# Maxima of two attention heads in the row halves of TensorE, and the inverse's level masks put on its product

## The chip, the cores and the metric

The kernel runs on one core of a Trainium2 chip. The metric is the device time of one execution in microseconds (us), as the median of several runs. The engines are TensorE (PE, with its weight loads as PEld), VectorE (DVE), ScalarE (ACT), GpSimd (POOL) and SyncE (SP), which issues nearly all DMAs.

## The reference, cut to what matters

For x, two sequences of 2048 tokens and 256 columns, normalised to xn, the result is `x + s * silu(f)`. Here s is an RWKV7 layer (four heads of 64, a state per head that each token decays and corrects) and f a causal attention with 16 heads of 16 columns, followed by a mixture of four experts:

```
S = S * dt[:, :, None, :] + sa[..., None] * (kkt * at)[:, :, None, :] + vt[..., None] * kt[:, :, None, :]
y = jnp.einsum('bhvk,bhk->bhv', S, rt)
...
scores = jnp.einsum('bhqd,bhkd->bhqk', q, k) * HD ** (-0.5)
scores = jnp.where(causal[None, None], scores, -jnp.inf)
attn = jax.nn.softmax(scores, axis=-1)
```

A softmax does not depend on what is subtracted from its row before the exponential; the kernel subtracts a maximum that it makes ahead.

## The kernel before, in words

Three phases follow each other: recurrent (0 to 1164 us), attention (to 2086) and expert (to 2838).

**Recurrent.** 16 turns of 128 tokens of both sequences, in chunks of 64; a turn's work is three strands whose pieces are interleaved by hand (`give_way`): front (mixes, projections, norms of the next tokens; the last turn has none), back (products of the chunk, its triangular inverse, the chunks' states), tail (output norm, W_o). The inverse of a unit triangular 64 x 64 matrix is built in five levels: PE multiplies `inv` with the level's part of the matrix (z, `pairwise(4, ...)`; all of these matmuls stand at L435), ACT copies z to `zz` (L645), PE multiplies zz with both factors (`inverse_step`), DVE adds the products to `inv` and `invT` (L885, L886). The level's part is `lj`, which DVE makes ahead from the matrix `am[:, :, 0, :]` and a table of masks `lev` (L860 for the first level, in two halves inside `base`; L880 for the others). `s_lj` tells PE that lj is there.

**Attention.** `ITS` = 8 iterations (four heads of one sequence each) of 40 steps: `STEPS` lists for each of four query blocks of 512 (qc) its 4, 8, 12 or 16 key tiles of 128. In a step, for step g+1, PE makes the transposed scores in two halves of two heads (`scores`, L1168; q and k are split in bf16 parts, stacked to 96 rows, with two more rows for the negative maximum; masks on the diagonal, L1171), ACT takes their exponential (L1231), and PE makes the weighted sums of step g with four heads in the four column tiles (`sums`, L1187). When a query block ends, ACT copies the sums out (`keep_out`, L1221). The maxima that go into the two rows are made ahead, from the untransposed scores: `max_entries` lists units (one bank of PSUM each: one head of 384 or 512 keys, two of 256, four of 128), `maxima` makes them on PE (L1147, mask L1151) into a ring of three banks (`RING`), and DVE reduces each with one instruction (L1249). When a block's units are done ("T"), PE transposes the result (L1139), DVE makes two rows of it (L1261, L1263) and SP stores them as rows 96 and 97 of qa (L1073). `plan` spreads the entries over the steps in proportion to the costs that it is given; most steps get four units. Of a step's units about a third stand after the first scores, half after the second, the rest behind the sums.

SP loads k (`ka`) and q (`qa`) parts with six DMAs of 64 KB for each block (L1065), in an order sorted by due step; the first iteration's four blocks come before the first row of maxima.

**Expert.** Not touched.

Of the kernel before, what the change touches and what calls it, by code (L numbers as in the profile page):

```python
# [4 lines left out]

# [106 lines left out]
def recurrent_phase(nc, io, keep, signal):  # L112
# [13 lines left out]
    with ctx:  # L126
# [51 lines left out]
        lj = [sb(f"lj{i}", [128, PAIRS, 64]) for i in range(2)]  # L178
# [39 lines left out]
        s_lj, (s_z, s_zsb, s_inv, s_invsb) = sig("level_off", LEVELS), (sig(n, LEVELS - 1) for n in (  # L218
# [67 lines left out]
        def _(pe):  # L286
# [118 lines left out]
            def back(t, give_way):  # L405
# [32 lines left out]
                for lev in range(LEVELS - 1):  # L438
                    if lev:
                        pe.wait_ge(s_invsb.sem, s_invsb.at(t, lev))  # L440
                    pe.wait_ge(s_lj.sem, s_lj.at(t, lev + 2))
                    pairwise(4, lj[lev % 2], inv).then_inc(s_z.sem, s_z.up())
                    give_way()
                    pe.wait_ge(s_zsb.sem, s_zsb.at(t, lev + 1))
                    if lev == 0:
                        pe.wait_ge(s_base.sem, s_base.at(t, 2))
                    if lev < LEVELS - 2:
                        pairwise(5, invT, zz)
                    pairwise(6, zz, invT).then_inc(s_inv.sem, s_inv.up())
                    give_way()  # L450
# [79 lines left out]
        def _(act):  # L530
            back_signals, tail_signals = (s_zsb, s_gsb, s_usb, s_ysb), (s_ycsq, s_lngn, s_gstd, s_outsb)
# [107 lines left out]
            def back(t, give_way):  # L639
# [44 lines left out]
        def _(dve):  # L684
            back_signals = (s_amsb, s_base, s_lj, s_invsb, s_state, back_step)
# [162 lines left out]
            def back(t, give_way):  # L848
# [3 lines left out]
                def base(p):  # L852
# [7 lines left out]
                    ve.tensor_tensor(lj[0][:, p, :], am[:, p, 0, :], wide("lev", 0, 64, n), ALU.mult)  # L860
                    dve.wait_ge(back_step.sem, back_step.at(t))
                    ve.tensor_tensor(inv[:, p, :], inv[:, p, :], wide("eye64", n=n), ALU.add).then_inc(s_lj.sem, s_lj.up())  # L862
# [86 lines left out]
FIRST_STEP = {qc: STEPS.index((qc, 0)) for qc in range(QC)}  # L949
RING = 3  # L950
LEAD = 3
# [7 lines left out]
def max_entries():  # L959
# [3 lines left out]
    def units(it, qc):  # L963
        for kc in range(qc + 1):
            for qt in range(4 * qc, 4 * qc + 4):
                width = min(512, 128 * (qt + 1) - 512 * kc)
                heads = 512 // width
                for h in range(0, 4, heads):
                    yield ("U", it, qc, kc, qt, h, heads, width)
# [12 lines left out]
def plan(entries):  # L982
# [4 lines left out]
    cost = lambda e: 0.6 if e[0] == "T" else 0.1 + e[6] * e[7] / 960  # L987
# [20 lines left out]
def attention_phase(nc, io, keep, signal):  # L1008
# [3 lines left out]
    with ctx:  # L1012
# [9 lines left out]
        qa = [sb(f"qa{b}", [NROW, QC, 4, 512], BF16) for b in range(B)]  # L1022
        ka = [sb(f"ka{b}", [NROW, 4, T], BF16) for b in range(B)]
        v_st = [sb(f"v_st{b}", [128, KTS, 4, 32]) for b in range(B)]
        pt = [[sb(f"pt{x}{i}", [128, 2, 512]) for i in range(2)] for x in range(2)]
# [13 lines left out]
        in_slot = {g: [k for k, at_ in enumerate(slot) if at_ == g] for g in set(slot)}  # L1039
        t_place = {e[1:3]: k for k, e in enumerate(entries) if e[0] == "T"}  # L1040
        last_unit = {e[1:3]: k for k, e in enumerate(entries) if e[0] == "U"}

        s_load = [[sig(f"loaded{b}{c}", 1, 16 * 12).sem for c in range(QC)] for b in range(B)]
        s_mload = [[sig(f"m_loaded{b}{c}", 1, 16 * 2).sem for c in range(QC)] for b in range(B)]
# [10 lines left out]
        def _(sp):  # L1055
            def load(it, c):

                u, b = divmod(it, B)
                tok = slice(512 * c, 512 * c + 512)
                if u:  # L1060
                    sp.wait_ge(s_pv, (it - B) * NS + FIRST_STEP[3] + 4 * c + 4)
                for to, n, parts in ((ka[b][0:NP, :, tok], "k", PARTS_K), (qa[b][0:NP, c, :, :], "q", PARTS_Q)):
                    for r, k in enumerate(parts):
                        src = io[n + "_dram"][k, b, u * 64:u * 64 + 64, tok]
                        sp.dma_start(to[AD * r:AD * r + AD, :, :], src.rearrange("(h d) t -> d h t", d=AD)  # L1065
                                     ).then_inc(s_load[b][c], 16)
# [28 lines left out]
        def _(pool):  # L1095
# [20 lines left out]
            pool.wait_ge(s_load[1][QC - 1], 16 * 12)  # L1116
# [7 lines left out]
        def _(pe):  # L1124
# [4 lines left out]
            def maxima(ks):  # L1129

                for k in ks:
                    e = entries[k]
                    out = pm[:, k % RING, :]
                    if k >= RING:
                        pe.wait_ge(s_red, k - RING + 1)
                    if e[0] == "T":
                        _, it, qc = e
                        pe.wait_ge(s_m, it * QC + qc + 1)
                        last = nc.tensor.transpose(out[0:16, 0:128], m[:, qc, :], const("ident"))  # L1139
                    else:  # L1140
                        _, it, qc, kc, qt, h0, heads, width = e
                        u, b = divmod(it, B)
                        if (qt, h0) == (4 * qc, 0) and kc == 0:
                            pe.wait_ge(s_load[b][qc], 192 * (u + 1))
                        for i in range(heads):
                            at_ = width * i
                            last = mm(out[:, at_:at_ + width], qa[b][0:NP, qc, h0 + i, 128 * (qt % 4):128 * (qt % 4) + 128],  # L1147
                                      ka[b][0:NP, h0 + i, 512 * kc:512 * kc + width], start=True, stop=kc != qc,
                                      skip_group_check=True)
                            if kc == qc:  # L1150
                                last = mm(out[:, at_ + width - 128:at_ + width], ident16, neg_qk, start=False, stop=True,  # L1151
                                          skip_group_check=True)
                    last.then_inc(s_max, 1)

            def scores(g, x):
# [3 lines left out]
                qc, j = STEPS[s]  # L1159
                off = max(0, 128 * (j - 4 * qc))  # L1160
                if j == 0 and x == 0:
                    pe.wait_ge(s_mload[b][qc], 32 * (u + 1))
                if g:
                    pe.wait_ge(s_p[x], g)
                for y in range(2):
                    h = 2 * x + y
                    diag = j >= 4 * qc
                    last = mm(sc[x][:, y, off:512], ka[b][:, h, 128 * j:128 * j + 128],  # L1168
                              qa[b][:, qc, h, off:512], start=True, stop=not diag)
# [4 lines left out]
            def sums(g):  # L1174
# [11 lines left out]
                for h in range(4):  # L1186
                    last = mm(po[32 * h:32 * h + 32, off:512], v_st[b][:, j, h, :],  # L1187
                              pt[h // 2][g % 2][:, h % 2, off:512], start=(j == 0), stop=(j == 4 * qc + 3),
# [8 lines left out]
            for g in range(ITS * NS):  # L1197
                ks = in_slot.get(g, [])
                a, z = (len(ks) + 1) // 3, (len(ks) + 1) // 3 + len(ks) // 2
# [6 lines left out]
                maxima(ks[:a])  # L1206
                if g + 1 < ITS * NS:
                    scores(g + 1, 1)
                maxima(ks[a:z])
                sums(g)  # L1210
                maxima(ks[z:])

        @block.scalar
        def _(act):
# [8 lines left out]
            for g in range(ITS * NS):  # L1223
# [5 lines left out]
                for x in range(2):  # L1229
                    act.wait_ge(s_sc[x], g + 1)  # L1230
                    nc.scalar.activation(pt[x][g % 2][:, :, off:512], sc[x][:, :, off:512], ACT.Exp).then_inc(s_p[x], 1)  # L1231
# [5 lines left out]
        def _(dve):  # L1237
# [7 lines left out]
            for k, e in enumerate(entries):  # L1245
                dve.wait_ge(s_max, k + 1)
                if e[0] == "U":
                    _, it, qc, kc, qt, h0, heads, width = e
                    ve.tensor_reduce(mx[:, h0:h0 + heads, qt, kc:kc + 1].rearrange("p h o -> p (h o)"),  # L1249
                                     pm[:, k % RING, 0:heads * width].rearrange("p (h w) -> p h w", h=heads),  # L1250
                                     axis=AX.X, op=ALU.max).then_inc(s_red, 1)
                    if k == last_unit[it, qc]:
                        dve.wait_ge(s_red, k + 1)
                        ve.tensor_reduce(m[:, qc, :].rearrange("p (h q) -> p h q", h=4), mx[:, :, 4 * qc:4 * qc + 4, :],
                                         axis=AX.X, op=ALU.max).then_inc(s_m, 1)
                else:
                    _, it, qc = e
                    if it:
                        before, b = divmod(it - 1, B)
                        dve.wait_ge(s_mload[b][qc], 32 * (before + 1))  # L1260
                    ve.tensor_scalar(mrow[:, qc, 0, :], pm[0:16, k % RING, 0:128], -1.0, None, ALU.mult).then_inc(s_mhi, 1)  # L1261
                    dve.wait_ge(s_mhi, it * QC + qc + 1)
                    ve.scalar_tensor_tensor(mrow[:, qc, 1, :], pm[0:16, k % RING, 0:128], -1.0, mrow[:, qc, 0, :],  # L1263
# [584 lines left out]
def host_tables():  # L1848
# [21 lines left out]
    put("lev", two(np.concatenate([off(2 ** k).T for k in range(1, LEVELS)], axis=1)))  # L1870
# [43 lines left out]
```

## Time and profile before

| | |
|---|---|
| median of 3 runs | 2839.18 us (2837.93 to 2847.41) |
| the profiled execution | 2840.27 us, its span 2838.2, mean granted TensorE clock 0.972 |
| PE busy | 2560.2 us, 90% of the span |
| DVE busy | 1943.7 us, 68% |
| ACT busy | 1326.5 us, 47% |
| maxima on DVE (L1249) | 1120 instructions, 709.2 us |
| maxima on PE (L1147, L1151) | 1280 and 512 matmuls |
| copies of z on ACT (L645) | 80, 47.3 us |

The span is the time from the first to the last instruction on the core. An engine's busy share is an average over three phases with different limits, so it is read by phase below. A matmul's duration in the trace runs until its modelled end, while the next begins earlier; the spacing of starts tells what one costs in a row of them.

### The profile page before, as it was taken

To read this page: it belongs to the slowest core of one execution; us is meant where nothing else is said; L and a number is where in the kernel's file an instruction comes from. 1 tells how busy PE (TensorE), PEld (TensorE's weight loads), DVE (VectorE), ACT (ScalarE), POOL (GpSimd) and SP (SyncE) were. 2 spreads that over 40 slices of the span, in tenths; PEclk is the share of its full clock that TensorE was granted. 3 is DMA by queue.
4 is the path that set the end of the run, shared out by engine and by line. 5 is a ranking of instruction groups with operands and counts; after the bars stand their busy time and mean duration, and the time that the engine had idled before them with its cause. 6 is when DMAs were issued, how large, how long until landed. Compare 5 with 4: busy or idle time off the path is not lost. (4 is left out here: it accounts for less than half of the span.)

```text
span 2838.2 us, 67712 instructions
## 1 busy us (share of the span) xinstructions
PE 2560.2 (90%) x26848; PEld 1824.0 (64%) x26848; DVE 1943.7 (68%) x3776; ACT 1326.5 (47%) x2025; POOL 78.7 (3%) x94
## 2 busy tenths in 40 slices
PE   6888888888888887599999999999959999999999
PEld 4777777777776776333333333333329999999998
DVE  6767667667676675398888888888625656556564
ACT  3333333333333332146666666666644454444544
POOL 0000000000000000210000000000042000000000
PEclk9999999999999999699999999999979999999999
DMA  2000000000100000121011011010031010110100
GB/s 71 13 21 21 21 21 21 21 21 21 26 23 18 23 17 17 49 68 57 20 46 53 22 47 48 18 57 5 16 98 40 23 37 18 37 31 24 36 19 26
DMA packets 138288, 90.24 MB, mean 32 GB/s; under 512 B 68544, under 2 KB 130624, under 8 KB 138048
## 3 DMA queue, kind: packets, MB, share of 16 engines
q1 hardware_dynamic: 136448, 81.34, 10.1%
q0 software_dynamic: 1600, 5.24, 0.6%
q8 instruction: 207, 3.39, 0.5%
q14 instruction: 33, 0.27, 0.0%
HBM read 56.89 MB, written 29.36 MB: 30 GB/s over the span
## 5 line engine op out<-in xcount | busy, mean ns | idle before, releaser
L1249 DVE TENSOR_REDUCE a_mx<-a_pm 128x1 f32<-128x512 f32 (+3 forms) x1120 | 709.2, 672 | 144.9 <-PE a_pm L1147 83.5
L1231 ACT ACTIVATE a_pt<-a_sc 128x1024 f32<-128x1024 f32 (+3 forms) x640 | 544.9, 897 | 359.9 <-PE a_sc L1171 185.8
L1147 PE MATMUL a_pm<-a_ka,a_qa 96*128 96x512 bf16 (+3 forms) x1280 | 402.0, 354 | 15.2 <-DMA a_qa<-q_scratch 11.1
L1168 PE MATMUL a_sc<-a_qa,a_ka 98*128 98x512 bf16 (+3 forms) x1280 | 354.2, 349 | 29.4 <-ACT a_pt L1231 18.5
L1147 PEld LDWEIGHTS a_pm<-a_ka,a_qa 96*128 96x128 bf16 x1280 | 123.3, 98 | 306.5 <-DVE a_mx L1249 214.1
L1187 PE MATMUL a_po<-a_pt,a_v_st 128*32 128x512 f32 (+3 forms) x2560 | 300.9, 542 | 0.1
L1774 DVE TENSOR_TENSOR e_h_lo<-v_all,e_h_hi 128x512 fp32r<-128x512 f32 x208 | 145.7, 701 | 188.5 <-ACT e_h_hi L1621 187.4
L1168 PEld LDWEIGHTS a_sc<-a_qa,a_ka 98*128 98x128 bf16 x1280 | 116.7, 98 | 147.3 <-ACT a_pt L1231 58.9
L1619 ACT ACTIVATE v_all<-e_ps 128x512 f32<-128x512 f32 x176 | 103.5, 588 | 123.8 <-PE e_ps L1511 123.1
L1511 PE MATMUL e_ps<-e_h_hi,e_e_l_hi 128*128 128x256 f32 x512 | 147.7, 288 | 0.0
L1511 PE MATMUL e_ps<-e_h_lo,e_e_l_hi 128*128 128x256 f32 x512 | 144.8, 283 | 0.0
L1511 PE MATMUL e_ps<-e_h_hi,e_e_l_lo 128*128 128x256 f32 x512 | 144.8, 283 | 0.0
L885 DVE TENSOR_TENSOR r_inv<-r_inv,r_ps 128x512 f32<-128x512 f32 x64 | 43.9, 687 | 127.2 <-PE r_ps L435 127.2
L435 PE MATMUL r_ps<-r_zz,r_invT 64*64 64x64 f32 x2048 | 82.8, 237 | 46.8 <-ACT r_zz L645 46.8
L435 PE MATMUL r_ps<-r_inv,r_lj 64*64 64x64 f32 x2560 | 94.4, 224 | 32.1 <-DVE r_inv L862 27.6
L435 PEld LDWEIGHTS r_ps<-r_inv,r_lj 64*64 64x64 f32 x2560 | 83.7, 138 | 55.9 <-issue 55.9
L435 PEld LDWEIGHTS r_ps<-r_zz,r_invT 64*64 64x64 f32 x2048 | 74.0, 150 | 70.1 <-issue 70.1
L1187 PEld LDWEIGHTS a_po<-a_pt,a_v_st 128*32 128x32 f32 x2560 | 50.4, 108 | 105.7 <-issue 62.5
L1621 ACT ACTIVATE e_h_hi<-v_all 128x512 fp32r<-128x512 f32 x176 | 111.2, 632 | 5.6
L645 ACT ACTIVATE r_zz<-r_ps 128x512 f32<-128x512 f32 x80 | 47.3, 591 | 138.7 <-PE r_ps L435 138.7
L1171 PE MATMUL a_sc<-a_masks 128*128 128x128 bf16 x512 | 103.0, 221 | 0.0
L1151 PE MATMUL a_pm<-a_masks 128*128 128x128 bf16 x512 | 99.6, 223 | 0.0
(316 smaller groups left out, 5681.0 us busy)
## 6 DMA issues: line engine op xcount, KB each, us to landing
a_ka<-k_scratch SPq DMA_DIRECT2D x192, 64.0 KB, 2.3
a_qa<-q_scratch SPq DMA_DIRECT2D x192, 64.0 KB, 2.3
o_scratch<-a_o_sb SPq DMA_DIRECT2D x32, 256.0 KB, 2.6
v_all<-o_scratch SPq DMA_DIRECT2D x256, 32.0 KB
q_scratch<-r_q_part SPq DMA_DIRECT2D x192, 32.0 KB, 1.8
k_scratch<-r_k_part SPq DMA_DIRECT2D x192, 32.0 KB, 1.5
r_x_tok<-in_x SPq DMA_DIRECT2D x32, 128.0 KB, 2.1
s_scratch<-r_s_tok SPq DMA_DIRECT2D x32, 128.0 KB, 1.7
```

The source lines that it names most:

```text
L435: last = mm(ps[q, bk, 64 * p:64 * p + 64], left[q, p, :], right[q, p, :], start=True, stop=True)
L1147: last = mm(out[:, at_:at_ + width], qa[b][0:NP, qc, h0 + i, 128 * (qt % 4):128 * (qt % 4) + 128], ka[b][0:NP, h0 + i, 512 * kc:512 * kc + ...
L1151: last = mm(out[:, at_ + width - 128:at_ + width], ident16, neg_qk, start=False, stop=True, skip_group_check=True)
L1168: last = mm(sc[x][:, y, off:512], ka[b][:, h, 128 * j:128 * j + 128], qa[b][:, qc, h, off:512], start=True, stop=not diag)
L1171: last = mm(sc[x][:, y, off:off + 128], ident16, neg_kq, start=False, stop=True)
L1187: last = mm(po[32 * h:32 * h + 32, off:512], v_st[b][:, j, h, :], pt[h // 2][g % 2][:, h % 2, off:512], start=(j == 0), stop=(j == 4 * qc ...
L1231: nc.scalar.activation(pt[x][g % 2][:, :, off:512], sc[x][:, :, off:512], ACT.Exp).then_inc(s_p[x], 1)
L1249: ve.tensor_reduce(mx[:, h0:h0 + heads, qt, kc:kc + 1].rearrange("p h o -> p (h o)"), pm[:, k % RING, 0:heads * width].rearrange("p (h w) ...
L1511: last = mm(out, a, b, start=(n == 0), stop=(n == len(products) - 1))
L1619: f(tmp[m % 2][:, :, :], two, ACT.Gelu).then_inc(by["A"].sem, by["A"].up())
L1621: f(hi[dst][:, o:o + 2, :], tmp[m % 2][:, :, :], ACT.Copy).then_inc(s_hi.sem, s_hi.up())
L1774: ve.tensor_tensor(lo[dst][:, o:o + 2, :], tmp[m % 2][:, :, :], hi[dst][:, o:o + 2, :], ALU.subtract).then_inc(s_lo.sem, s_lo.up())
```

## The change

**The inverse (recurrent).** lj is gone. PE multiplies the whole `am[:, :, 0, :]` with inv, and the level's mask is put on the product: DVE writes `zz` = z x mask (with the table's untransposed masks), in the place of ACT's copy.

**The maxima (attention).** q and k for the maxima are held apart from those for the scores (`qm`, `km`): the products of the two leading parts, four of 16 rows each, for two heads one above the other in 128 rows. A pair of heads is two matmuls of 64 rows in the two row halves of PE (`tile_position=(64 * y, 0)`), into two banks of the ring, and two reductions, one per bank; a pair of width 256 or less holds two heads in each bank. The ring still has three banks. A step's first pair stands after the first scores, its last behind the sums. The weights for the sums lie in one tile per parity. Loads: 8 DMAs of 32 KB for each block of km and qm, beside the six for ka and qa; q blocks in a ring of three.

```diff
-                    pe.wait_ge(s_lj.sem, s_lj.at(t, lev + 2))
-                    pairwise(4, lj[lev % 2], inv).then_inc(s_z.sem, s_z.up())
+                    else:
+                        pe.wait_ge(s_first.sem, s_first.at(t, 2))
+                    pairwise(4, am[:, :, 0, :], inv).then_inc(s_z.sem, s_z.up())
...
-                    act.wait_ge(s_z.sem, s_z.at(t, lev + 1))
-                    f(zz[:, :, :].rearrange("p a c -> p (a c)"), ps[:, 4, :], ACT.Copy).then_inc(s_zsb.sem, s_zsb.up())
...
-                    ve.tensor_tensor(lj[0][:, p, :], am[:, p, 0, :], wide("lev", 0, 64, n), ALU.mult)
...
-                    if lev < LEVELS - 2:
-                        ve.tensor_tensor(lj[(lev + 1) % 2][:, :, :], am[:, :, 0, :], wide("lev", 64 * lev + 64, 64 * lev + 128),
-                                         ALU.mult).then_inc(s_lj.sem, s_lj.up())
+                    dve.wait_ge(s_z.sem, s_z.at(t, lev + 1))
+                    ve.tensor_tensor(zz[:, :, :], ps[:, 4, :].rearrange("p (a c) -> p a c", c=64),
+                                     wide("lev", 64 * lev, 64 * lev + 64), ALU.mult).then_inc(s_zsb.sem, s_zsb.up())
...
-    cost = lambda e: 0.6 if e[0] == "T" else 0.1 + e[6] * e[7] / 960
+    cost = lambda e: 0.6 if e[0] == "T" else 0.3 + 2 * e[6] * e[7] / 960
...
-                    out = pm[:, k % RING, :]
-                    if k >= RING:
-                        pe.wait_ge(s_red, k - RING + 1)
+                    out = [pm[:, n % RING, :] for n in range(ends[k - 1] if k else 0, ends[k])]
+                    if ends[k] > RING:
+                        pe.wait_ge(s_red, ends[k] - RING)
...
+                        for i in range(slots):
+                            for y in range(2):
+                                rows = slice(64 * y, 64 * y + 64)
+                                last = mm(out[y][:, width * i:width * i + width],
+                                          qm[rows, q_at, pair + i, 128 * (qt % 4):128 * (qt % 4) + 128],
+                                          km[b][rows, pair + i, 512 * kc:512 * kc + width], start=True, stop=kc != qc,
+                                          tile_position=(64 * y, 0), skip_group_check=True)
...
-                maxima(ks[:a])
+                maxima(ks[:1])
                 if g + 1 < ITS * NS:
                     scores(g + 1, 1)
-                maxima(ks[a:z])
+                maxima(ks[1:len(ks) - 1])
                 sums(g)
-                maxima(ks[z:])
+                maxima(ks[max(1, len(ks) - 1):])
...
+                    for y in range(2):
+                        ve.tensor_reduce(heads.rearrange("p (i y) -> p y i", y=2)[:, y, :],
+                                         pm[:, (ends[k] - 2 + y) % RING, 0:slots * width].rearrange("p (i w) -> p i w", i=slots),
+                                         axis=AX.X, op=ALU.max).then_inc(s_red, 1)
```

`ends[k]` counts the banks used up to entry k, and `s_red` the reductions done.

What this moves on DVE in the recurrent phase, from level 2 to level 3 of one turn (r_inv and r_invT take the inverse's products, r_nrm and r_xr belong to the front strand). Before:

```order
L880 TENSOR_TENSOR r_lj1<-r_am,cst 128x512
L770 TENSOR_SCALAR r_kmod<-r_av,vec 128x256 x2
...
L885 TENSOR_TENSOR r_inv<-r_inv,r_ps 128x512
L886 TENSOR_TENSOR r_invT<-r_invT,r_ps 128x512
...
L780 SCALAR_TENSOR_TENSOR r_xr<-r_rT,vec,r_kmod 128x256 x2
L784 TENSOR_SCALAR r_nrm<-r_ps 128x512
L880 TENSOR_TENSOR r_lj0<-r_am,cst 128x512
L788 TENSOR_TENSOR r_kk<-r_kk,r_nrm 128x512
L790 TENSOR_TENSOR r_av<-r_kk,r_av 128x512
L885 TENSOR_TENSOR r_inv<-r_inv,r_ps 128x512
```

Now:

```order
L878 TENSOR_TENSOR r_zz<-r_ps,cst 128x512
L769 TENSOR_SCALAR r_kmod<-r_av,vec 128x256 x2
...
L883 TENSOR_TENSOR r_inv<-r_inv,r_ps 128x512
L884 TENSOR_TENSOR r_invT<-r_invT,r_ps 128x512
...
L779 SCALAR_TENSOR_TENSOR r_xr<-r_rT,vec,r_kmod 128x256 x2
L783 TENSOR_SCALAR r_nrm<-r_ps 128x512
L878 TENSOR_TENSOR r_zz<-r_ps,cst 128x512
L787 TENSOR_TENSOR r_kk<-r_kk,r_nrm 128x512
L789 TENSOR_TENSOR r_av<-r_kk,r_av 128x512
L883 TENSOR_TENSOR r_inv<-r_inv,r_ps 128x512
```

Where DVE made the lj of the next level from SBUF, it now reads this level's z from PE's bank, at the same place among the front strand's work.

On PE, two ordinary steps of attention (a_pm are the maxima, a_sc0 and a_sc1 the two halves of scores, a_po the sums). Before:

```order
L1147 MATMUL a_pm<-a_ka1,a_qa1 128x512
L1168 MATMUL a_sc0<-a_qa0,a_ka0 128x512 x2
L1147 MATMUL a_pm<-a_ka1,a_qa1 128x512
L1168 MATMUL a_sc1<-a_qa0,a_ka0 128x512 x2
L1147 MATMUL a_pm<-a_ka1,a_qa1 128x512 x2
L1187 MATMUL a_po<-a_pt00,a_v_st0 32x512 x2
L1187 MATMUL a_po<-a_pt10,a_v_st0 32x512 x2
L1147 MATMUL a_pm<-a_ka1,a_qa1 128x512
```

Now:

```order
L1196 MATMUL a_pm<-a_km0,a_qm 128x512 x2
L1223 MATMUL a_sc0<-a_qa,a_ka1 128x512 x2
L1196 MATMUL a_pm<-a_km0,a_qm 128x512 x2
L1223 MATMUL a_sc1<-a_qa,a_ka1 128x512 x2
L1242 MATMUL a_po<-a_pt1,a_v_st1 32x512 x4
L1196 MATMUL a_pm<-a_km0,a_qm 128x512 x2
```

Four units at three places have become two pairs: one between the two halves of the scores, one behind the sums and next to the following step's first scores.

On SP, the loads at the start of attention up to the first row of maxima. Before:

```order
L1065 DMA a_ka0<-k_scratch 16x4x512 x6
L1065 DMA a_qa0<-q_scratch 16x4x512 x6
...
L1065 DMA a_ka0<-k_scratch 16x4x512 x6
L1065 DMA a_qa0<-q_scratch 16x4x512 x6
L1073 DMA a_qa0<-a_mrow 1x16x128 x4
```

Now:

```order
L1082 DMA a_km0<-k_scratch 16x2x512 x8
L1073 DMA a_ka0<-k_scratch 16x4x512 x6
L1082 DMA a_qm<-q_scratch 16x2x512 x8
L1073 DMA a_qa<-q_scratch 16x4x512 x6
...
L1082 DMA a_km0<-k_scratch 16x2x512 x8
L1073 DMA a_ka0<-k_scratch 16x4x512 x6
L1111 DMA a_qa<-a_mrow 1x16x128 x2
```

48 loads stood ahead of the first row; now there are 98 (three blocks of k and q, 28 each, and the fourth block's k, 14).

## Rows read from the trace of the kernel before

**Rows 1.** Stretches: from:to, us, then busy us (instructions) of PE, PEld, DVE, ACT, POOL.
```profile
0.00:1164.20 1164.20, 985.70 (x15104) 809.66 (x15104) 785.15 (x1668) 414.86 (x801) 0.20 (x4) 0.96 0.09 23
...
1250.00:1980.00 730.00, 714.01 (x5098) 273.17 (x5097) 615.65 (x1023) 460.82 (x551) 8.72 (x9) 1.00 0.12 36
```

**Rows 2.** Timeline of PE, one step: start us, us, engine, line, operation, count.
```profile
1640.96 0.39 PE L1147 MATMUL a_pm<-a_ka,a_qa 96*128 96x512 bf16 x1
1641.19 0.60 PE L1168 MATMUL a_sc<-a_qa,a_ka 98*128 98x512 bf16 x2
...
1642.28 0.60 PE L1147 MATMUL a_pm<-a_ka,a_qa 96*128 96x512 bf16 x2
1642.80 1.07 PE L1187 MATMUL a_po<-a_pt,a_v_st 128*32 128x512 f32 x8
1643.80 0.39 PE L1147 MATMUL a_pm<-a_ka,a_qa 96*128 96x512 bf16 x1
```

**Rows 3.** Timeline of DVE: a run of eight, and an ordinary step.
```profile
1196.75 4.88 DVE L1249 TENSOR_REDUCE a_mx<-a_pm 128x1 f32<-128x512 f32 x8 [0.19 <-PE a_pm L1147]
...
1644.23 2.59 DVE L1249 TENSOR_REDUCE a_mx<-a_pm 128x1 f32<-128x512 f32 x4 [0.25 <-PE a_pm L1147]
```

**Rows 4.** Copies of the sums, 1500 to 1950 (four per iteration): first and last start.
```profile
L1221 ACT COPY a_o_sb<-a_po x17: 579/580/586, 1504.2 to 1943.2; 128x512 f32<-128x512 f32 x17
```

**Rows 5.** Waits, 0 to 1164: us in total, times, longest.
```profile
PE r_ps L435 <- ACT r_zz L645: 47.6, 20, 2.9
```

**Rows 6.** Timeline of PE, levels 3 and 4 of one turn.
```profile
649.55 1.15 PE L435 MATMUL r_ps<-r_inv,r_lj 64*64 64x64 f32 x32
650.63 1.99 PE L313 MATMUL r_ps<-r_xsq,r_wk 128*128 128x256 f32 x8
655.53 1.40 PE L435 MATMUL r_ps<-r_zz,r_invT 64*64 64x64 f32 x32 [2.91 <-ACT r_zz L645]
656.67 1.97 PE L435 MATMUL r_ps<-r_invT,r_zz 64*64 64x64 f32 x32
658.57 2.52 PE L371 MATMUL r_ps<-r_wv,r_xsq 128*128 128x256 f32 x8
```

**Rows 7.** Timeline of ACT in the same turn.
```profile
654.82 0.57 ACT L645 ACTIVATE r_zz<-r_ps 128x512 f32<-128x512 f32 x1
```

**Rows 8.** Timeline of DVE in the same turn: base, then level 3.
```profile
621.04 0.42 DVE L860 TENSOR_TENSOR r_lj<-r_am,cst 128x256 f32<-128x256 f32 x1
621.37 0.42 DVE L862 TENSOR_TENSOR r_inv<-r_inv,cst 128x256 f32<-128x256 f32 x1
...
651.99 0.68 DVE L880 TENSOR_TENSOR r_lj<-r_am,cst 128x512 f32<-128x512 f32 x1
```

**Rows 9.** Hand-over from DVE to PE in the timeline; DVE's reductions by form.
```profile
1204.80 1.01 DVE L1249 TENSOR_REDUCE a_mx<-a_pm 128x1 f32<-128x384 f32 x2
...
1205.41 0.34 PE L1147 MATMUL a_pm<-a_ka,a_qa 96*128 96x384 bf16 x1
...
L1249 DVE TENSOR_REDUCE a_mx<-a_pm 128x1 f32<-128x512 f32 x896 | 581.0, 687 | 112.0 <-PE a_pm L1147 83.5 <-PE a_pm L1151 23.2
L1249 DVE TENSOR_REDUCE a_mx<-a_pm 128x1 f32<-128x384 f32 x128 | 66.6, 553 | 9.1 <-PE a_pm L1151 7.7
```

**Rows 10.** Timeline of PE: sums of two narrow steps.
```profile
1654.02 0.85 PE L1187 MATMUL a_po<-a_pt,a_v_st 128*32 128x384 f32 x8
...
1656.02 0.64 PE L1187 MATMUL a_po<-a_pt,a_v_st 128*32 128x256 f32 x8
```

**Rows 11.** Stretch of the first 21 steps, columns as in rows 1.
```profile
1189.60:1271.70 82.10, 76.46 (x448) 27.09 (x449) 73.56 (x125) 35.73 (x43) 9.87 (x12) 0.92 0.20 59
```

**Rows 12.** SP's DMA issues, and PE's first scores.
```profile
668.75 1.41 SPq L255 DMA_DIRECT2D q_scratch<-r_q_part  x3
...
1184.36 2.77 SPq L1065 DMA_DIRECT2D a_qa<-q_scratch  x6
...
1189.64 0.58 PE L1168 MATMUL a_sc<-a_qa,a_ka 98*128 98x512 bf16 x1 [9.18 <-DMA a_qa<-a_mrow]
```

More of the change, by code:

```diff
@@ L4 @@
 import math
+from itertools import accumulate
 FP32 = mybir.dt.float32
@@ L966, in units @@
                 width = min(512, 128 * (qt + 1) - 512 * kc)
-                heads = 512 // width
-                for h in range(0, 4, heads):
-                    yield ("U", it, qc, kc, qt, h, heads, width)
+                if width <= 256:
+                    yield ("U", it, qc, kc, qt, 0, 2, width)
+                else:
+                    for pair in range(2):
+                        yield ("U", it, qc, kc, qt, pair, 1, width)
     entries, pending = [], []
@@ L1138, in maxima @@
                         pe.wait_ge(s_m, it * QC + qc + 1)
-                        last = nc.tensor.transpose(out[0:16, 0:128], m[:, qc, :], const("ident"))
+                        last = nc.tensor.transpose(out[0][0:16, 0:128], m[:, qc, :], const("ident"))
                     else:
-                        _, it, qc, kc, qt, h0, heads, width = e
+                        _, it, qc, kc, qt, pair, slots, width = e
                         u, b = divmod(it, B)
-                        if (qt, h0) == (4 * qc, 0) and kc == 0:
-                            pe.wait_ge(s_load[b][qc], 192 * (u + 1))
@@ L1145, in maxima @@
[L1145 to L1152, printed above, removed]
+                        q_at = (it * QC + qc) % QRING
@@ new lines, in maxima @@
+                        if qt == 4 * qc and kc == 0 and pair == 0:
+                            pe.wait_ge(s_km[b][qc], KM_LANDED[b] * (u + 1))
+                            pe.wait_ge(s_qm[q_at], 128 * turns(it * QC + qc))
+                        for i in range(slots):
[5 more added lines that the diff above has]
+                                          tile_position=(64 * y, 0), skip_group_check=True)
@@ L1153, in maxima @@
+                        if kc == qc:
+                            for i in range(slots):
+                                for y in range(2):
+                                    last = mm(out[y][:, width * i + width - 128:width * i + width], ident16, neg_qk,
+                                              start=False, stop=True, skip_group_check=True)
                     last.then_inc(s_max, 1)
@@ L1247, in _ @@
                 if e[0] == "U":
[L1248 to L1251, printed above, removed]
+                    _, it, qc, kc, qt, pair, slots, width = e
+                    heads = mx[:, :, qt, kc] if slots == 2 else mx[:, 2 * pair:2 * pair + 2, qt, kc]
+                    for y in range(2):
+                        ve.tensor_reduce(heads.rearrange("p (i y) -> p y i", y=2)[:, y, :],
+                                         pm[:, (ends[k] - 2 + y) % RING, 0:slots * width].rearrange("p (i w) -> p i w", i=slots),
+                                         axis=AX.X, op=ALU.max).then_inc(s_red, 1)
                     if k == last_unit[it, qc]:
-                        dve.wait_ge(s_red, k + 1)
+                        dve.wait_ge(s_red, ends[k])
                         ve.tensor_reduce(m[:, qc, :].rearrange("p (h q) -> p h q", h=4), mx[:, :, 4 * qc:4 * qc + 4, :],
@@ L1869, in host_tables @@
     put("low0t", two(off(1).T))
-    put("lev", two(np.concatenate([off(2 ** k).T for k in range(1, LEVELS)], axis=1)))
+    put("lev", two(np.concatenate([off(2 ** k) for k in range(1, LEVELS)], axis=1)))
     put("reset", np.broadcast_to((np.arange(COLS) % CH != 0), (128, COLS)))
```

109 lines of the change are left out of this document (72 added, 37 removed).

## Prediction

> **What bounds the kernel now.** I read the stretches first [rows 1]. TensorE (PE) is the busiest engine: 986 of 1164 us in the recurrent phase and 714 of 730 in the middle of attention, where VectorE (DVE) has 616. The expert phase is left alone. So a change pays where it takes work or a wait from PE, and costs where it makes PE wait.
>
> *Attention.* One ordinary step lasts 2.84 us, from the maximum at 1640.96 to the one at 1643.80 [rows 2]. It is PE's sum: eight matmuls of width 512, 0.22 apart (1640.96 to 1641.19 and on, the last two from 1642.28), are through at 1642.72; 0.08 later the weighted sums begin, and they take 1.00. DVE's four reductions fill 2.59 and leave 0.25 idle [rows 3]. Where they follow each other without a pause, eight take 4.88: 0.60 each, with 0.69 for the last [rows 3]. An iteration of 40 steps takes (1943.2 - 1504.2) / 4 = 109.75 us [rows 4].
>
> *Recurrent.* PE waits for ACT's copy of z 47.6 us, 20 times, up to 2.9 [rows 5]. In one turn, z of level 3 begins at 649.55 and is there at 650.7, when PE goes on to the k products; they end at 652.6, and then PE stands until 655.53 [rows 6]. The copy that it waits for starts only at 654.82 [rows 7], because ACT's order puts a chain of the front strand before it. After such a wait PE runs slower: 1.40 and 1.97 us for 32 matmuls that took 1.15 before, 2.52 for eight that took 1.99 [rows 6].
>
> **Part B, the inverse.** Removed: ACT's 80 copies, and on DVE per turn two halves of lj (0.42) and four whole ones (0.68). Added on DVE: five zz = z x table. Its nearest row is lj itself, same size and operation, 0.68 [rows 8]; it reads PE's bank instead of SBUF. The ends are 0.57 (ACT's copy from that bank [rows 7]) and 0.84 (two halves [rows 8]); I take 0.69. DVE's total hardly moves.
>
> - Base: an lj half stands ahead of the inv that PE awaits (621.04, 621.37 [rows 8]); both halves go, 0.33 apiece, 0.67 per turn.
> - Level 3: the zz stands where DVE makes lj at 651.99 [rows 8], and z is ready since 650.7. With the base's 0.67 it ends at 652.0, just as PE is through with the k products (652.6 - 0.67 = 651.9). The wait of 2.9 goes. The last turn has no front strand, so 15 x 2.9 = 43.5 of the 47.6.
> - Clock: the extra 0.25 + 0.82 + 0.53 = 1.6 stands behind that wait. Read turn by turn, 10 of 16 turns have some of it, about 14 us together; part may move elsewhere, so I take 0.75 a turn.
> - Levels 0, 1, 2, 4: zz comes where lj stood or somewhat later, while PE has products of the front strand, like the 2 us at level 3 [rows 6]. I cost these at nothing; without that cover each would cost up to its own 0.69.
>
> What queues behind the new wait on DVE: at level 3 kk and av, for which z comes 1.3 us early; at level 4 the decayed kk and r, which the chunks need only after the inverse.
>
> Sum: 15 x (0.67 + 2.9 + 0.75) = **-65**. Ends: -50 (no clock, some of the wait left) and -75 (the clock back in every turn).
>
> **Part A, the maxima.** 1120 units become 576 pairs with 1152 reductions. Nothing here runs two row halves over the same columns; the nearest row is the weighted sums, where four column tiles share PE and eight matmuls of width 512 end in 1.07 [rows 2], so I take a pair to run side by side in 0.22 (the other end, one after the other, is a rival). Each passage between whole rows and halves I cost at 0.09, about the gap ahead of the sums (ends: nothing, or double).
>
> The cost is the ring: three banks, two per pair. A pair may start when the first reduction of the pair before it has ended. From a maximum's start to its reduction's start: 1643.80 to 1644.23, 0.43 [rows 2, 3]. The reduction: 0.69 [rows 9]. From its end to PE: a 384-wide one (0.55) from 1204.80 lets a matmul go at 1205.41, so 0.06 [rows 9]. **No two pairs start closer than 0.43 + 0.69 + 0.06 = 1.18 us.**
>
> A two-pair step puts pair A between the scores and pair B behind the sums. A to B: 0.22 + 0.09 + 0.44 (second scores) + 0.09 + 1.00 = 1.83, more than 1.18. B to the next A: PE's work is 0.22 + 0.09 + 0.44 + 0.09 = 0.84, so the ring decides, 1.18. The step: **3.01 against 2.84**; without the ring 2.67.
>
> An iteration, by where the planner puts the pairs:
> - 17 steps with two unmasked pairs and wide scores: 17 x 0.17 = +2.9.
> - 11 steps with masked pairs. A mask of 128 columns is a quarter of 0.22, 0.06; two run in whole rows after the pair, and the reductions wait for them. A to B 1.95, B to A 1.18 + 0.09 + 0.12 = 1.39: 3.34 against 2.84 + 4 x 0.06 = 3.08; more with a third entry. I take +0.35: +3.9.
> - 3 narrow steps with two pairs, now about 2.0 (1654.02 to 1656.02 [rows 10]): less lies between the pairs and two passages come in, 2.6. I take +0.57: +1.7.
> - 9 steps with one pair: the work of one matmul less, a passage more, -0.06 each: -0.5.
>
> Sum +8.0. Steps 21 to 39 of the first iteration, six whole ones and the 20 steps of the last that carry maxima are 7.0 iterations: **+56**. The first 21 steps (82.1 us, DVE busy 73.6 [rows 11]) hold 66 pairs: 66 x 1.2 = 79, with three transposes and the 8.5 us of pauses they have now some 90: **+8**.
>
> *Start.* SP issues 98 loads before the first row of maxima, where it issued 48; six take 2.77, 0.468 apiece, and small ones no less (three of 32 KB in 1.41) [rows 12]. Scores wait for that row, 9.18 us now [rows 12]: 50 x 0.468, **+23**, with PE idle.
>
> Attention: 56 + 8 + 23 = **+87**. Ends: +50 (passages and masks hidden, narrow steps unchanged) and +115 (every step in the dearer class).
>
> **The sum.** 2840.3 (the profiled run) - 65 + 87 = 2862. That run is 1.1 us above the median of 2839.2, which I leave; I predict **2862**.
>
> A rule of the Trainium skill (TensorEngine Tiling (Array Packing), Key Properties) says that changing the tiling mode drains TensorE. The trace agrees at the sums, where 0.08 passes [rows 2].
>
> **Rivals.**
> 1. *PE sets the step* (faster). The ring decides only while reduction and hand-over take more than 0.84 - 0.43 = 0.41 after the wait for the product. Below that a step takes 2.67: 17 x -0.17, masked steps -0.1, the others equal, together -4 per iteration, -28 in 7; with the start's +23 and -65: 2770. For it: PE has 714 of the 730 us, and PE is relieved. Against: reductions take 0.69 [rows 9]. 7%. The Trainium skill (TensorEngine Tiling (Array Packing), Theoretical Speedup) promises up to twice the speed for a contraction of 64 or less; that would be this rival. The Trainium skill's same page (PSUM Bottleneck) warns that emptying PSUM does not get faster.
> 2. *Attention at its low end* (a little faster): masks hide in the ring's wait, narrow steps stay as they are. 2840 - 65 + 52 = 2827. 20%.
> 3. *zz comes late*: DVE, held by kk, xr and nrm, has it no sooner than ACT did. Only the base is won, 10: 2840 - 10 + 87 = 2917. Against: lj stands at 651.99 [rows 8]. 8%.
> 4. *Row halves run one after the other*: 0.22 more for each of 576 pairs, and all of it lies on the path: +127, 2989. 7%. Nothing in this trace excludes it.
>
> **Numbers.** My forecast has 52%, and 6% is for what I overlook. The range 2795 to 2925 leaves out rivals 1 and 4 and half of the rest. 0.3%, 8.5 us, is about what a measurement can tell from no change. Forecast (2862, give or take 25): slower 38, same 11, faster 3. Rival 2: faster 13, same 6, slower 1. Rival 1: faster 7. Rivals 3 and 4: slower 15. The rest: 2, 1, 3. Faster 0.25, same 0.18, slower 0.57.
>
> **What would show it.** Right: first scores near 1189.6 - 65 + 23 = 1148; some 118 us per iteration between copies of the sums; PE idle ahead of a pair, released by a reduction, some 0.3 once per ordinary step; at level 3 PE's wait for zz under 0.5. Wrong: pairs that start less than 1.1 apart, or their two matmuls 0.2 apart; an iteration under 112; a recurrent phase that shrinks by less than 45.

## The result, and the profile after

The changed kernel takes 2869.2 us (median of 4 runs, 2866.37 to 2874.51) against 2838.55 for the kernel before. The ratio is 1.0099, with a 95% interval of 1.0075 to 1.0124: slower by 1%, more than the 0.3% that a measurement can tell. 2862 was predicted, range 2795 to 2925.

The profiled execution of the changed kernel has a span of 2864.6 us, 26.4 more than before. Five stretches make up the difference. The boundaries are SP's first load of attention, PE's first scores, the third copy of the sums (24 steps) and the last one.

| stretch | before | after | difference | predicted |
|---|---|---|---|---|
| recurrent phase | 1164.3 | 1100.5 | -63.8 | -65 |
| its end to the first scores | 25.4 | 48.4 | +23.0 | +23 |
| first scores to third copy | 94.4 | 109.8 | +15.4 | about +8 |
| third to last copy | 797.9 | 846.1 | +48.2 | about +56 |
| last copy to the end | 756.2 | 759.8 | +3.6 | 0 |

SP's first load, before and in the changed kernel:

```profile
1164.27 2.89 SPq L1065 DMA_DIRECT2D a_ka<-k_scratch  x6
...
1100.47 3.81 SPq L1082 DMA_DIRECT2D a_km<-k_scratch  x8
```

The copies are read from one row per window, first the kernel before (first copy, then the third; first and thirty-second):

```profile
L1221 ACT COPY a_o_sb<-a_po x3: 579/586/586, 1215.9 to 1284.1; 128x512 f32<-128x512 f32 x3
...
L1221 ACT COPY a_o_sb<-a_po x32: 579/579/586, 1215.9 to 2082.0; 128x512 f32<-128x512 f32 x32
```

and then the changed kernel, with the 17 copies that span four iterations as in [rows 4]:

```profile
L1275 ACT COPY a_o_sb<-a_po x3: 585/585/586, 1180.8 to 1258.7; 128x512 f32<-128x512 f32 x3
...
L1275 ACT COPY a_o_sb<-a_po x32: 580/585/586, 1180.8 to 2104.8; 128x512 f32<-128x512 f32 x32
...
L1275 ACT COPY a_o_sb<-a_po x17: 585/585/586, 1492.7 to 1959.9; 128x512 f32<-128x512 f32 x17
```

An iteration is (1959.9 - 1492.7) / 4 = 116.8 us, where it was 109.75.

**The ordinary step.** PE's timeline of the changed kernel, which answers to [rows 2]. L1196 are the pairs, L1223 the scores, L1242 the sums:

```profile
1618.90 0.39 PE L1196 MATMUL a_pm<-a_km,a_qm 64*128 64x512 bf16 x2
1619.23 0.61 PE L1223 MATMUL a_sc<-a_qa,a_ka 98*128 98x512 bf16 x2
1620.09 0.39 PE L1196 MATMUL a_pm<-a_km,a_qm 64*128 64x512 bf16 x2 [0.25 <-DVE a_mx L1306]
1620.41 0.61 PE L1223 MATMUL a_sc<-a_qa,a_ka 98*128 98x512 bf16 x2
1620.94 1.07 PE L1242 MATMUL a_po<-a_pt,a_v_st 128*32 128x512 f32 x8
1621.94 0.28 PE L1196 MATMUL a_pm<-a_km,a_qm 64*128 64x128 bf16 x4
1622.16 0.40 PE L1203 MATMUL a_pm<-a_masks 128*128 128x128 bf16 x4
```

The pair at 1618.90 stands behind the sums. The next can start only at 1620.09, 1.19 later, and PE stands idle before it until a reduction of DVE releases it: the ring's 1.18 of the prediction. From there to the next pair behind the sums are 1.85 (predicted 1.83). The step is 3.04, against 2.84 before and 3.01 predicted. Two matmuls of a pair show 0.39 together, as one alone does, and the scores follow 0.32 or 0.33 after the pair's start. If the two together take 0.22, as one alone did [rows 2], 0.10 is left for the passage to whole rows. The pair of 256 columns at 1621.94 fits this: the masks follow it after 0.22, which is 0.10 less for half the columns.

The stretch in the middle of attention, and PE's waits in it (us, times, longest), to set beside [rows 1]:

```profile
1250.00:1980.00 730.00, 658.66 (x4824) 195.43 (x4822) 559.88 (x977) 452.48 (x525) 6.24 (x6) 1.00 0.20 55
```

```profile
PE a_pm L1196 <- DVE a_mx L1306: 51.4, 172, 0.6
PE a_sc L1223 <- ACT a_pt L1285: 16.9, 26, 0.7
```

PE is busy less, 659 us of 730 where it had 714, and so is DVE, 560 where it had 616; and yet less gets done (an iteration takes 7 us longer), because PE waits 51.4 us, in 172 places, for a bank of the ring.

**The inverse.** PE and DVE at level 3 of a turn, beside [rows 6] and [rows 8]:

```profile
613.48 1.15 PE L435 MATMUL r_ps<-r_inv,r_am 64*64 64x64 f32 x32
614.56 1.99 PE L313 MATMUL r_ps<-r_xsq,r_wk 128*128 128x256 f32 x8
616.82 1.15 PE L435 MATMUL r_ps<-r_zz,r_invT 64*64 64x64 f32 x32 [0.27 <-DVE r_zz L878]
617.77 1.13 PE L435 MATMUL r_ps<-r_invT,r_zz 64*64 64x64 f32 x32
```

```profile
615.99 0.68 DVE L878 TENSOR_TENSOR r_zz<-r_ps,cst 128x512 f32<-128x512 f32 x1
```

The wait of 2.91 is 0.27 now, the products behind it take 1.15 and 1.13 where they took 1.40 and 1.97, and DVE's zz costs 0.68. Over the phase PE's waits for zz, for inv and for am read, first in the kernel before (its wait for zz is in [rows 5]):

```profile
PE r_ps L435 <- DVE r_inv L862: 27.6, 16, 2.3
...
PE r_ps L423 <- DVE r_am L870: 9.3, 16, 5.0
```

and then in the changed kernel:

```profile
PE r_ps L435 <- DVE r_inv L860: 24.2, 16, 2.1
...
PE r_ps L435 <- DVE r_zz L878: 8.7, 20, 1.0
...
PE r_ps L423 <- DVE r_am L868: 5.3, 2, 5.0
```

The wait for zz was 47.6 us and is 8.7.

**The start.** SP's store of the first row of maxima, and PE's first scores, beside [rows 12]:

```profile
1143.57 2.77 SPq L1073 DMA_DIRECT2D a_ka<-k_scratch  x6
1146.38 1.24 SPq L1111 DMA_DIRECT2D a_qa<-a_mrow  x2
```

```profile
1148.91 0.58 PE L1223 MATMUL a_sc<-a_qa,a_ka 98*128 98x512 bf16 x1 [19.72 <-DMA a_qa<-a_mrow]
```

### The profile page after: what moved, and what is told of

Read it like the earlier page. It is cut to its first block and busy times, and to the rows that moved or that the text cites. A ratio compares the mean times of both kernels' runs of the same rounds, so it can differ in the third digit from the quotient of the medians.

```text
span 2864.6 us, 68169 instructions
## 1 busy us (share of the span) xinstructions
PE 2527.3 (88%) x26848; PEld 1727.8 (60%) x26848; DVE 1934.3 (68%) x3792; ACT 1302.2 (45%) x1945; POOL 78.7 (3%) x94
## 5 line engine op out<-in xcount | busy, mean ns | idle before, releaser
L1285 ACT ACTIVATE a_pt<-a_sc 128x1024 f32<-128x1024 f32 (+3 forms) x640 | 563.4, 897 | 421.5 <-PE a_sc L1226 246.1
L1223 PE MATMUL a_sc<-a_qa,a_ka 98*128 98x512 bf16 (+3 forms) x1280 | 361.8, 354 | 43.0 <-DMA a_qa<-a_mrow 21.4
L1196 PE MATMUL a_pm<-a_km,a_qm 64*128 64x512 bf16 (+3 forms) x1280 | 223.1, 362 | 103.9 <-DVE a_mx L1306 80.3
L1196 PEld LDWEIGHTS a_pm<-a_km,a_qm 64*128 64x128 bf16 x1280 | 56.6, 93 | 421.4 <-DVE a_mx L1306 365.6
L1242 PE MATMUL a_po<-a_pt,a_v_st 128*32 128x512 f32 (+3 forms) x2560 | 303.7, 547 | 0.1
L1223 PEld LDWEIGHTS a_sc<-a_qa,a_ka 98*128 98x128 bf16 x1280 | 98.0, 98 | 183.4 <-issue 112.8
L435 PE MATMUL r_ps<-r_inv,r_am 64*64 64x64 f32 x2560 | 92.6, 222 | 28.7 <-DVE r_inv L860 24.2
L435 PEld LDWEIGHTS r_ps<-r_inv,r_am 64*64 64x64 f32 x2560 | 82.5, 135 | 52.6 <-issue 52.6
L1242 PEld LDWEIGHTS a_po<-a_pt,a_v_st 128*32 128x32 f32 x2560 | 50.6, 108 | 97.6 <-issue 47.8
L1568 PEld LDWEIGHTS e_ps<-e_h_lo,e_e_l_hi 128*128 128x128 f32 x512 | 98.2, 192 | 0.4
L1568 PEld LDWEIGHTS e_ps<-e_h_hi,e_e_l_hi 128*128 128x128 f32 x512 | 98.2, 192 | 0.4
L1568 PEld LDWEIGHTS e_ps<-e_h_hi,e_e_l_lo 128*128 128x128 f32 x512 | 98.2, 192 | 0.0
L1568 PE MATMUL e_ps<-e_e_down_hi,e_h_hi 128*128 128x256 f32 x256 | 75.4, 294 | 18.9 <-DVE e_h_lo L1831 18.9
```

The source lines that it names most:

```text
L435: last = mm(ps[q, bk, 64 * p:64 * p + 64], left[q, p, :], right[q, p, :], start=True, stop=True)
L1196: last = mm(out[y][:, width * i:width * i + width], qm[rows, q_at, pair + i, 128 * (qt % 4):128 * (qt % 4) + 128], km[b][rows, pair + i, 5 ...
L1285: nc.scalar.activation(pt[g % 2][:, 2 * x:2 * x + 2, off:512], sc[x][:, :, off:512], ACT.Exp).then_inc(s_p[x], 1)
L1568: last = mm(out, a, b, start=(n == 0), stop=(n == len(products) - 1))
```

## The experiments

**1. The two parts apart.** The first kernel has the lines of the recurrent phase from the changed kernel and attention from the one before; the second the other way round.

> The kernel before with part B alone (masks on the product, zz on DVE, no lj). Theory (the two parts are independent, B takes PE's wait for ACT's copy): 2838.6 - 64 = about 2775, recurrent phase near 1100 us, attention 922 as before. Rival (part of the shorter recurrent phase is only moved, because attention's start waits for something else): over 2795.

> The kernel before with part A alone (pairs in row halves, halved loads). Theory: 2838.6 + 87 to 95 = 2926 to 2934, recurrent phase 1164 us, an iteration of 117 us, first scores 23 us later after the phase's start than before. Rival (A and B disturb each other): under 2915 or over 2945.

Part B alone: 2782.4 us against 2839.2, ratio 0.9795 (0.9772 to 0.9818). Part A alone: 2932.4, ratio 1.0335 (1.0313 to 1.0358). -57 and +93 make +36, and both together gave +31; the repeat under 4 put B at -62. So the parts add to within 5 us, and the change as a whole hides a gain of 2% behind a loss of 3.3%. One thing is coarser than expected: with the same instructions the recurrent phase itself is not the same from one profiled execution to the next. With lj it lasted 1164.3 and 1153.6 us (before, and part A alone); without, 1112.0 (part B alone), 1100.5 (the changed kernel) and 1096.4 (the kernel under 5). The table's -63.8 is therefore good to some 10 us. The spread goes with the granted clock: PE's waits for zz and inv are 8.8 and 24.2 us in part B alone, as in the changed kernel, but PE is busy for 976.5 us there at a mean granted clock of 0.97, and for 964.2 at 0.98 in the changed kernel (columns as in [rows 1]):

```profile
0.00:1111.90 1111.90, 976.50 (x15104) 798.94 (x15104) 786.64 (x1652) 370.12 (x721) 0.20 (x4) 0.97 0.10 24
...
0.00:1100.40 1100.40, 964.23 (x15104) 788.61 (x15104) 786.85 (x1652) 370.11 (x721) 0.20 (x4) 0.98 0.10 25
```

**2. Another order of the same instructions.** In the step, both halves of the scores come first, then the first pair, the sums, and the other pairs:

```diff
                 if g + 1 < ITS * NS:
                     scores(g + 1, 0)
-                maxima(ks[:1])
-                if g + 1 < ITS * NS:
                     scores(g + 1, 1)
-                maxima(ks[1:len(ks) - 1])
+                maxima(ks[:1])
                 sums(g)
-                maxima(ks[max(1, len(ks) - 1):])
+                maxima(ks[1:])
```

> The changed kernel with the same instructions in another order: both halves of the scores, the first pair, the sums, the other pairs. Ring theory: between the pairs lie now 0.22 + 0.09 + 1.00 = 1.31 and 0.22 + 0.09 + 0.87 + 0.09 = 1.27 us of PE's own work, both over the 1.18 that the ring asks, so a step of two pairs falls from 3.01 to about 2.6, an iteration from 117 to 103 to 106, and the time to 2770 to 2795. Rival (the passages between tiling modes and PE's own work make the step): one passage fewer, 0.09 a step, an iteration of 114, 2845 to 2850.

2831.0 us, ratio 0.9974 (0.9955 to 0.9993): 38 less than the changed kernel, between the two expectations and nearer to the rival's. PE's timeline shows both why and why not more:

```profile
1601.56 0.27 PE L1185 MATMUL a_pm<-cst,a_m 128*16 128x128 f32 x1
...
1602.76 0.39 PE L1196 MATMUL a_pm<-a_km,a_qm 64*128 64x512 bf16 x2
1603.94 0.39 PE L1196 MATMUL a_pm<-a_km,a_qm 64*128 64x512 bf16 x2 [0.79 <-DVE a_mx L1304]
...
1625.60 0.39 PE L1196 MATMUL a_pm<-a_km,a_qm 64*128 64x512 bf16 x2
1625.92 1.07 PE L1242 MATMUL a_po<-a_pt,a_v_st 128*32 128x512 f32 x8
1626.92 0.39 PE L1196 MATMUL a_pm<-a_km,a_qm 64*128 64x512 bf16 x2
1627.24 1.04 PE L1223 MATMUL a_sc<-a_qa,a_ka 98*128 98x512 bf16 x4
1628.21 0.39 PE L1196 MATMUL a_pm<-a_km,a_qm 64*128 64x512 bf16 x2
```

The ordinary step (1625.60 to 1628.21) is 2.61, as the ring theory has it, without a wait; it beats the 2.84 of the kernel before. But where a step holds a transpose (L1185) ahead of two pairs, this order puts the transpose in the first pair's place and both pairs behind the sums, and PE waits 0.79 between them: 3.8 us for such a step, two in an iteration. Three more steps of an iteration, with three entries of pairs, lose 0.52 to 0.92 in the same way (3.9 to 4.3 us each). I had not counted these steps, and an iteration came to 110.5 us instead of 103 to 106.

**3. The row of maxima earlier.** SP stores the first row after the loads of two blocks:

```diff
-                    events.append((slot[t_place[it, c]] + 0.5, 3, it, c))
+                    events.append((-8.5 if i == 0 else slot[t_place[it, c]] + 0.5, 3, it, c))
```

> The changed kernel with the first row of maxima stored after the loads of two blocks (56 DMAs) instead of 98. Theory (SP's issues at 0.468 us set the start of the scores): first scores about 17 us earlier, 2869 - 17 = 2852, between 2850 and 2857. Rival (the loads' transfer or the maxima themselves set the start, or later loads come late in exchange): 2862 or more.

2855.5 us, ratio 1.0058 (1.0040 to 1.0077): 14 less than the changed kernel. The phase begins at 1103.8 and the first scores stand at 1136.54, 32.7 later instead of 48.4. The store is issued at 1134.07, 4 us after SP has come to it; now it waits for the maxima.

**4. Both mended, and the transposes placed.** A step's transpose goes with its first pair; of three pairs one stands between the halves of the scores; the early row is in. The second kernel also moves the loads for the maxima of the first two blocks ahead of those for the scores. The third is part B alone again.

```diff
+                pairs = [n for n, k in enumerate(ks) if entries[k][0] == "U"]
+                z = pairs[(len(pairs) + 1) // 2] if len(pairs) > 1 else len(ks)
+                a = pairs[1] if len(pairs) > 2 else 0
...
-                maxima(ks[:1])
+                maxima(ks[:a])
...
+                maxima(ks[a:z])
                 sums(g)
-                maxima(ks[1:])
+                maxima(ks[z:])
```

> The changed kernel with the pairs between scores and sums (a step's transpose beside its first pair, and of three pairs one between the halves of the scores) and the early row of maxima. Ring theory: what the order before this one lost in steps with a transpose and two pairs behind the sums (3.8 us, four per iteration) falls to about 2.7, an iteration from 110.6 to about 106, 7 x -4.5 = -31, and the early row -14: 2831 - 45 = 2786, between 2775 and 2800. Rival (DVE or ACT sets the pace of an iteration and only the sum of steps counts): an iteration stays at 110, 2812 to 2820.

> The same, and at the start the loads for the maxima of two blocks (32 DMAs) ahead of those for the scores of the first (12), then the row of maxima. Theory (SP's issues at 0.468 us set the start): first scores 6 to 8 us earlier than with the early row alone, 2786 - 7 = 2779. Rival (DVE's reductions and the row's store set it by now): within 3 us of the run before.

> Part B alone once more, on the same chip as the two orders: 2782 as before. If the ring theory holds for whole iterations, the new orders come to within 8 us of it or pass it; under the rival they stay 25 us or more above.

2807.8, 2808.0 and 2782.8 us (ratios 0.9876, 0.9881 and 0.9791). The first misses its expectation by 22, and both orders stay 25 us above part B alone, as the rival had it: an iteration is (1907.4 - 1469.0) / 4 = 109.6, not 106.

```profile
L1278 ACT COPY a_o_sb<-a_po x17: 585/585/586, 1469.0 to 1907.4; 128x512 f32<-128x512 f32 x17
```

Read step by step in the trace, the step with the transpose fell from 3.8 to 2.6, but the one ahead of it rose from 2.4 to 3.1: the transpose holds a bank too, and the pair behind it waits. The ring gave most of the loss to a neighbour. The rival's iteration of 110 came true, but the sum of DVE's or ACT's work does not explain it: between 1250 and 1980 us DVE is busy 602.4 and ACT 464.0 of 730, so neither is full. PE's wait for the ring fell there from 51.4 to 18.5 us, while its wait for ACT's exponentials rose from 16.9 to 27.1, in the main 0.96 to 1.08 at each block end. The second kernel changed nothing because its loads were not what I had meant: block 1's stood ahead of block 0's, so the first pair began 16.6 us after the phase's start instead of 12.0, and the 3.3 us won behind it were lost.

**5. Start and block ends.** The loads now in the intended order, and in the last step of a query block (`ends_of` lists these steps) the first pair back between the halves of the scores.

```diff
-                    ahead = 1.6 if it == 0 and c == 1 else 0
+                    ahead = 0.995 if it == 0 and c == 1 else 0
...
-                a = pairs[1] if len(pairs) > 2 else 0
+                a = pairs[1] if len(pairs) > 2 or len(pairs) > 1 and g in ends_of else 0
+                if len(pairs) == 1 and g in ends_of:
+                    a = z
```

> The new order of pairs with two mends: at the start the loads for the maxima of block 0 and then of block 1 lead (in the run before, block 1's stood first, so the first pair started 18 us behind the phase's start), and in the last step of a query block the first pair stands between the halves of the scores. Theory (start set by SP's issues up to the first pair, then by nine pairs): first scores 26 to 28 us after the phase's start instead of 34; block ends 2.6 instead of 2.9: 4 x 0.3 x 7 = 8; 2808 - 7 - 8 = 2793. Rival (block ends are ACT's chain whatever the order): 2800.

2801.1 us, ratio 0.9888 (0.9856 to 0.9920). The first scores came 26.7 us after the phase's start (1123.13, from 1096.4), so the start is nearly back at the 25.4 of the kernel before. The block ends stayed at 2.92, as the rival said. The ratio cannot be told from that of the first kernel under 4, though the start is 6 us shorter. More I did not get with pairs: the iteration of 109.8 equals that of the kernel before, the first 24 steps are 14 us longer, and part B alone stays 19 us ahead. Part B alone is the fastest version found, 2782 us, ahead of both kernels.

**6. One reduction shortened.** The most direct question to the ring: does it matter which of a pair's two reductions is faster? In each of the two kernels one of them reads half of its keys:

```diff
-                                         pm[:, (ends[k] - 2 + y) % RING, 0:slots * width].rearrange("p (i w) -> p i w", i=slots),
+                                         pm[:, (ends[k] - 2 + y) % RING, 0:256 if y == 0 and width == 512 else slots * width].rearrange("p (i w) -> p i w", i=slots),
```

(with `y == 1` in the other).

> The changed kernel, in which the first of a pair's two reductions reads only half of its 512 keys (left out: the other half of the keys in the maxima of every second head). Ring theory: the first reduction frees the bank 0.27 us earlier, so the ordinary step falls from 3.04 to 2.77 and an iteration from 117 to 108 to 111; 2869 - 7 x 7.5 = 2815, between 2800 and 2835. Rival (the sum of DVE's work sets the pace): the same here, since DVE has less work; told apart by the next run.

> The same with the second reduction of a pair instead of the first (left out: half of the keys in the maxima of the other heads). Ring theory: the bank that the next pair waits for is freed by the first reduction, so an ordinary step stays at 3.04; only where three pairs follow each other does the second count, about 0.1 each: 2869 - 5 to - 10 = 2859 to 2864. Rival (the sum of DVE's work): as in the run before, about 2815.

The first: 2816.5 us, ratio 0.9925 (0.9896 to 0.9954). The second: 2860.4, ratio 1.0083 (1.0051 to 1.0115). DVE is relieved by the same amount in both (its reductions of 512 keys and their halves take 489 and 490 us, where they took 558). By the medians the first wins 53 us and the second 9; these 9 are not clear of noise, since the ratio's interval overlaps that of the changed kernel. In the profiles, the stretch from the third to the last copy is 46.0 us shorter in the first and 3.9 in the second. PE's timeline with the first reduction shortened:

```profile
1612.62 0.39 PE L1196 MATMUL a_pm<-a_km,a_qm 64*128 64x512 bf16 x2
1612.94 0.61 PE L1223 MATMUL a_sc<-a_qa,a_ka 98*128 98x512 bf16 x2
1613.53 0.39 PE L1196 MATMUL a_pm<-a_km,a_qm 64*128 64x512 bf16 x2
1613.85 0.60 PE L1223 MATMUL a_sc<-a_qa,a_ka 98*128 98x512 bf16 x2
1614.39 1.07 PE L1242 MATMUL a_po<-a_pt,a_v_st 128*32 128x512 f32 x8
1615.39 0.39 PE L1196 MATMUL a_pm<-a_km,a_qm 64*128 64x512 bf16 x2
```

and with the second:

```profile
1632.82 0.39 PE L1196 MATMUL a_pm<-a_km,a_qm 64*128 64x512 bf16 x2
1633.14 0.60 PE L1223 MATMUL a_sc<-a_qa,a_ka 98*128 98x512 bf16 x2
1634.00 0.39 PE L1196 MATMUL a_pm<-a_km,a_qm 64*128 64x512 bf16 x2 [0.25 <-DVE a_mx L1306]
1634.32 0.60 PE L1223 MATMUL a_sc<-a_qa,a_ka 98*128 98x512 bf16 x2
1634.85 1.07 PE L1242 MATMUL a_po<-a_pt,a_v_st 128*32 128x512 f32 x8
1635.85 0.39 PE L1196 MATMUL a_pm<-a_km,a_qm 64*128 64x512 bf16 x2
```

From pair behind the sums to pair behind the sums: 2.77 in the first (the second pair comes after 0.91, which is the ring's sum with a reduction of 0.42: 0.43 + 0.42 + 0.06), 3.03 in the second (1.18, with the wait). That settles the ring for the ordinary step.

## Why the prediction was right

The mechanism was right: the ring's wait ends last in an ordinary step, SP's loads hold back the start, and the inverse loses its wait for ACT. That the total came within 7 us is in part luck. The two stretches of attention missed by 7.4 and 7.8 us in opposite directions, so 63.6 us stand against 64 predicted; and the inverse's -63.8 is one profile's value, put together from terms that were too large and a clock that gave more than was forecast.

- **Two-pair step, 3.01 against 2.84.** Measured 3.04. Its parts held one by one: 1.19 from the pair behind the sums to the next, 1.85 from there on. That the ring's wait ends last was shown by experiments 2 and 6: the order of the same instructions, and the length of one reduction, moved the step to 2.61 and 2.77.
- **An iteration, +8.0.** Measured +7.1. Single steps differ from my classes (a narrow step with two masked pairs took 2.95 where I had 2.6, block ends were 0.3 to 0.7 shorter than before), and the errors cancel in part.
- **First 24 steps, about +8.** Measured +15.4: the mis-sized term. I had taken DVE's pace for the dense stretch and the same pauses as before. But there PE waits for the ring as well, 18.3 us between 1149 and 1260, where its wait for DVE had been 3.1 before:

```profile
PE a_pm L1147 <- DVE a_mx L1249: 3.1, 16, 0.2
...
PE a_pm L1196 <- DVE a_mx L1306: 18.3, 38, 1.1
```

The ring need not be all of it. The granted clock of this stretch fell too, from 0.93 to 0.84, behind a longer idle time ahead of the first scores (19.72 us where it was 9.18; columns as in [rows 1]):

```profile
1189.60:1284.10 94.50, 88.86 (x564) 33.21 (x564) 84.31 (x145) 42.04 (x52) 9.87 (x12) 0.93 0.18 51
...
1148.90:1258.70 109.80, 88.38 (x564) 25.70 (x565) 86.16 (x150) 43.12 (x51) 9.83 (x12) 0.84 0.21 56
```

With the first reduction shortened (experiment 6) PE's wait for the ring here is 9.8 us, and the stretch still takes 105.8, at a clock of 0.82. How much is the ring's and how much the clock's stays open.

- **Start, +23.** Measured 23.0, and experiment 3 showed that it is the order on SP's queue. What I had not seen is that most of it can be avoided.
- **Row halves side by side, a passage of 0.09.** Both fit the rows (0.32 to 0.33 for a pair and its passage, 0.22 + 0.10). The Trainium skill (TensorEngine Tiling (Array Packing), Theoretical Speedup) speaks of up to twice the speed; the trace shows less, 0.32 for the pair and one passage in place of two matmuls' 0.44.
- **The inverse, -65.** The wait went from 47.6 to 8.7, 39 instead of 43.5. The base gave less than its 10: the prediction took both lj halves out at 0.33 apiece, but without lj, inv still waits for the instruction ahead of it:

```profile
584.50 0.43 DVE L856 TENSOR_TENSOR r_inv<-r_am,cst 128x256 f32<-128x256 f32 x1
584.85 0.42 DVE L857 TENSOR_TENSOR r_invT<-r_am,cst 128x256 f32<-128x256 f32 x1
585.30 0.42 DVE L860 TENSOR_TENSOR r_inv<-r_inv,cst 128x256 f32<-128x256 f32 x1
```

0.45 pass between the last two starts where 0.35 pass between the first two, so a half saves 0.2 and not 0.33. Two halves in 16 turns make some 7 us, which is what PE's waits show: 3.4 less for inv and 4.0 less for am. The rest of the -63.8 lies in PE's busy time: it fell by 21.5 us (985.7 to 964.2) as the granted clock of the phase rose from 0.96 to 0.98, more than the 11 that the prediction took for the clock. That part does not repeat: the profile of part B alone, under 1, is busy for 976.5. By the medians part B gave 57 and 62 us, in its range of 50 to 75.
- **Rivals.** PE as the bound (1) fell with the wait of 51.4 us. The low end (2), the late zz (3) and the row halves one after the other (4) are each excluded by a row above: +7.1 per iteration, 0.27 of wait, scores that follow a pair's start after 0.32, where two matmuls in turn would take 0.44.

## What to carry to other kernels

When a buffer ring is counted in banks and each item takes two of three, write down the shortest distance between two items (product to reader, reader, hand-over back) and lay the other work so that both gaps of a step are longer; here the same instructions in that order took 2.61 us a step instead of 3.04 (in an ordinary step; other steps of the iteration gave part of it back). A faster producer is worth nothing where the wait for its buffer already ends last. And measure the parts of a change apart: one of these two gains 2%, the other loses more than that.

## What was not expected

The recurrent phase with the same instructions varied by 16 us between profiled executions (1096.4 to 1112.0 us without lj) while PE's waits for zz and inv stayed the same, and ordinary steps of attention repeated to 0.01 us. And the order in which a transpose of one bank enters the ring moved a wait from one step to its neighbour (3.8 and 2.4 us became 2.6 and 3.1), with only 0.5 won over the two.
